# Weighting the returned rows at the end of a mixture-of-experts kernel: on one engine, or on three

**Trace summary.** One profiled execution on the slowest core, in us unless ns is written; L12 is line 12 of the kernel. 1 busy time (PEld: TensorE's weight loads), 2 busy tenths in 40 slices (PEclk: granted clock), 3 DMA queues, 4 the chain that ended last, 5 costly groups with the idle time before them and its releaser, 6 DMA issues. The chain is left out here.

```text
span 436.3 us, 7112 instructions
## 1 busy us (share of the span) xinstructions
PE 317.6 (73%) x1821; PEld 241.0 (55%) x1822; DVE 277.4 (64%) x1051; ACT 184.8 (42%) x398; POOL 187.0 (43%) x249
## 2 busy tenths in 40 slices
PE   3658999999772059999960499999961079999900
PEld 3656565468651047777750245445851079999900
DVE  3779786128888729999796981054978335545417
ACT  4669574337320018999780234122210034444400
POOL 3143140300577757777711441000777616766620
PEclk9969899999985559999985579999985579999965
DMA  8699550150111856766350029000145958787535
GB/s 279 251 384 371 191 199 0 33 161 0 33 54 51 152 130 166 208 189 187 94 186 11 0 78 307 2 1 0 45 128 183 181 183 264 260 273 257 182 120 173
DMA packets 50602, 65.04 MB, mean 149 GB/s; under 512 B 7332, under 2 KB 38481, under 8 KB 48512
## 3 DMA queue, kind: packets, MB, share of 16 engines
q1 hardware_dynamic: 31424, 38.51, 28.1%
q10 hardware_dynamic: 14400, 17.59, 13.4%
q0 software_dynamic: 4736, 8.47, 6.5%
HBM read 41.89 MB, written 12.94 MB: 126 GB/s over the span
## 5 line engine op out<-in xcount | busy, mean ns | idle before, releaser
L534 POOL DMA_INDIRECT expert_out<-slot_out,early x84 | 84.4, 1005 | 49.0 <-DVE early L1114 25.3
L520 POOL DMA_INDIRECT dispatched<-xmoe,pos x64 | 62.3, 974 | 89.1 <-DVE pos L988 70.8
L1369 PE MATMUL bank<-adjT,xagg 128*128 128x256 f32 (+1 forms) x248 | 90.3, 505 | 1.4 <-ACT xagg L793 0.8
L1369 PEld LDWEIGHTS bank<-adjT,xagg 128*128 128x128 f32 x248 | 46.4, 198 | 26.2 <-issue 22.2
L1284 PEld LDWEIGHTS bank<-ident,region 128*128 128x128 f32 x256 | 35.2, 160 | 34.6 <-issue 24.0
L1284 PE MATMUL bank<-ident,region 128*128 128x128 f32 x256 | 39.8, 306 | 18.3 <-DMA region<-in_adj_dram 15.2
L1398 PE MATMUL bank<-slotT,adjT 128*128 128x128 f32 x336 | 45.9, 281 | 0.0
L884 DVE TENSOR_SCALAR_CACHE_REDUCE hbuf<-region 128x2048 bf16<-128x2048 f32 x16 | 36.5, 2279 | 11.8 <-DMA region<-in_adj_dram 11.2
L1406 PE MATMUL bank<-ident,slot_in 128*128 128x128 f32 x84 | 24.3, 289 | 25.0 <-DMA slot_in<-dispatched 24.9
L1398 PEld LDWEIGHTS bank<-slotT,adjT 128*128 128x128 f32 x336 | 42.4, 198 | 0.0
L1037 DVE SCALAR_TENSOR_TENSOR adjT<-adjT 128x640 f32<-128x640 f32 (+1 forms) x45 | 40.6, 910 | 0.0
(11 more groups left out here) (174 smaller groups left out, 493.1 us busy)
## 6 DMA issues: line engine op xcount, KB each, us to landing
region<-in_adj_dram SPq DMA_DIRECT2D x16, 1024.0 KB, 6.0
adjT<-region ACTq DMA_DIRECT2D x42, 256.0 KB
slot_in<-dispatched SPq DMA_DIRECT2D x84, 65.0 KB, 2.1
region<-in_L_ffn_w_dram ACTq DMA_DIRECT2D x42, 128.0 KB
region<-in_L_ffn_w_dram SPq DMA_DIRECT2D x2, 2048.0 KB, 11.3
region<-expert_out SPq DMA_DIRECT2D x4, 512.0 KB, 5.6
adjT<-expert_out SPq DMA_DIRECT2D x4, 512.0 KB, 5.6
expert_out<-slot_out,early POOLq DMA_INDIRECT x84, 3.1
```

What stands on the lines that cost most here:

```text
L520: G.indirect_dma_start(out=dispatched, out_offset=bass.IndirectOffsetOnAxis(ap=pos[:, k, t:t + 1], axis=0), in_=xmoe[:, t, :], in_offset=N ...
L534: G.indirect_dma_start(out=expert_out, out_offset=bass.IndirectOffsetOnAxis(ap=early[:, s:s + 1], axis=0), in_=slot_out[:, h, :], in_offse ...
L1369: product = T.matmul(sum_bank(u), xagg[:, j, :], adjT[:, j, t0 * P:(t0 + n) * P], start=(j == 0), stop=last)
```

**Old kernel.**

| | us |
|---|---|
| time, median of 3 runs | 436.36 (434.47 to 439.34) |
| the profiled execution's own time | 438.12 |
| its span | 436.3 |
| VectorE (DVE) busy in it | 277.4 |
| ScalarE (ACT) busy in it | 184.8 |
| GpSimd (POOL) busy in it | 187.0 |

**Reference program.**

```python
    top_probs, top_idx = jax.lax.top_k(probs, 2)
    top_probs = top_probs / jnp.sum(top_probs, axis=-1, keepdims=True)
    dispatch = jnp.sum(jax.nn.one_hot(top_idx, n_experts, dtype=x.dtype) * top_probs[..., None], axis=-2)
    ...
    return jnp.einsum('bseo,bse->bso', expert_out, dispatch)
...
x = x + _L1_ffn_ref(...)
```

**Change tried.** ScalarE weights the second expert's rows in place, for all 16 tiles. GpSimd weights the first expert's rows in place for groups 2 and 3. VectorE weights and adds the first expert's rows of groups 0 and 1 as before, tile by tile; everything else it adds as whole groups of four tiles (128x512). Two semaphores carry the counts of weighted tiles; a semaphore that nothing used goes.

```diff
-        rstd_ready = sem("rstd_ready")
+        second_scaled = sem("second_scaled")
+        first_scaled = sem("first_scaled")
...
             return_rows(1)
+            for g in range(NG // 2, NG):
+                pool.wait_ge(tok_in[1][g], 16)
+                for t in range(g * GT, (g + 1) * GT):
+                    row = tok[1][:, t, 0, :]
+                    G.tensor_scalar(row, row, wrow[:, 0, t:t + 1], None, ALU.mult).then_inc(first_scaled, 1)
...
             beyond_main(act, more, one_more1)
+            for g in range(NG):
+                act.wait_ge(tok_in[1][g], 16)
+                for t in range(g * GT, (g + 1) * GT):
+                    row = tok[1][:, t, 1, :]
+                    nc.scalar.activation(row, row, ACT.Copy, scale=wrow[:, 1, t:t + 1]).then_inc(second_scaled, 1)
...
             for g in range(NG):
-                combine(1, g, xres)
+                dve.wait_ge(tok_in[1][g], 16)
+                x_part = xres[:, g * GT:(g + 1) * GT, :]
+                if g < NG // 2:
+                    for t in range(g * GT, (g + 1) * GT):
+                        steps.inc(V.scalar_tensor_tensor(out=xres[:, t, :], in0=tok[1][:, t, 0, :],
+                                                         scalar=wrow[:, 0, t:t + 1], in1=xres[:, t, :],
+                                                         op0=ALU.mult, op1=ALU.add))
+                else:
+                    dve.wait_ge(first_scaled, (g - NG // 2 + 1) * GT)
+                    steps.inc(V.tensor_tensor(x_part, x_part, tok[1][:, g * GT:(g + 1) * GT, 0, :], ALU.add))
+                steps.wait()
+                dve.wait_ge(second_scaled, (g + 1) * GT)
+                V.tensor_tensor(x_part, x_part, tok[1][:, g * GT:(g + 1) * GT, 1, :],
+                                ALU.add).then_inc(combined[1], 1)
```

**Estimate beforehand.** VectorE was taken to bound the tail, with the last group limited by the loads until about 428.7 us. Adds ending at 432.1 instead of 433.6 gave 436.4 - 1.5 = 434.9 us, between 432.6 and 437.2.

**Effect.** Change in run time: +0.82%.

The changed kernel takes 439.61 us (median of 42 runs, 436.34 to 442.28) against 436.76 for the kernel before in the same series (42 runs, 431.36 to 439.34): the medians lie 2.9 us apart. The ratio is 1.0082, 95% interval 1.0065 to 1.01, or 3.6 us. The ratio counts only fast runs, within 1.5% of the kernel's fastest, and one run of 431.36 us so leaves out the slower runs of the kernel before, which makes 3.6 us rather too much. The tails of the two traces differ by 3.0 us.

The account below looks back on a forecast made before the run.

Parts of the forecast that it names:

- VectorE's own work: In the tail, VectorE's work falls from 9.5 to 6.5 us: 8 operations of 0.30 us plus six adds of 0.69.
- 0.41 us a tile: ScalarE's weighting in the tail: 16 tiles at 0.41 us, 6.6 us in all, ending at 430.7 at the earliest.
- 0.44 us a tile: GpSimd's weighting in the tail: 0.44 us a tile, group 2 done at 429.0 and group 3 at 430.7.
- the sum: End of VectorE's adds: two of 0.69 us after the weighting at 430.7, so 432.1, 1.5 us earlier than 433.6.
- The store behind VectorE's last add: At the kernel's end: the store behind the last add stays, so the adds' 1.5 us shortens the whole kernel.
- The way to the other side: In the tail, memory shared with VectorE and loads slows GpSimd to twice its row: kernel about 438.4 us; no separate chance given.
- The expected 1.5 us: Whole kernel: 1.5 us faster, 0.35%, called of the size by which the three runs of before differ.

**Why the prediction was wrong.**

The prediction was 434.9 us, 1.5 us faster than before. Measured was 439.61 us, slower than before by 2.9 us (the medians) or 3.0 us (the two traces from the first load's issue on).

The main cause, 2.3 of the 3.0 us: the program ends only when every engine has run its closing drain, and GpSimd's drain ends 6.4 us after GpSimd's last instruction. Before, GpSimd was done at 418.4 us of the trace and drained at 424.8, unseen behind the loads and adds. The change gives GpSimd work until 431.8, so it drains until 438.2, while the last store had been waited for by 435.8. One 0.1 us instruction, put on GpSimd behind the last add of the kernel before and used by nobody, made that kernel 0.8% slower by itself (ratio 1.008, 1.0046 to 1.0114), with a drain that ended 4.0 us after SyncE was through. The other 0.7 us is VectorE waiting for GpSimd's weighted rows.

Step by step:

- VectorE's own work was to fall from 9.5 to 6.5 us: right. VectorE was busy for 6.49 us in the changed tail.
- ScalarE was to need 0.41 us a tile: a little high. Four tiles took 1.28 us, and ScalarE followed the loads, done at 428.8. VectorE waited for it once, for 0.24 us, in the first group.
- GpSimd was to need 0.44 us a tile, as in its earlier scaling: mis-sized. Eight tiles took 5.63 us in place of 3.5. So VectorE's last add came 10.24 us after the first landing, not 8.0 as the sum had it (432.1 - 424.1): 2.2 us, which turned the expected gain of 1.5 us into a loss of 0.7. About half of GpSimd's 2.1 us more is the operation itself: a tile took 0.59 us with VectorE idle, and with GpSimd writing to another tile rather than in place it still did. The other half, 1.0 us, came beside VectorE's adds: two tiles took 0.79 us, and the first, which started 0.06 us ahead of such an add, 1.16.
- The store behind VectorE's last add was to stay and set the end: this step failed. The store did stay (SyncE through 2.5 us after the last add, in both), but it no longer was the last thing. The prediction counted when engines are busy and what waits for data; it didn't ask when each engine could leave the program. This term was missing altogether, and it cost 2.3 to 2.4 us more.
- The way to the other side that was named, GpSimd slowed by VectorE and the loads using the same memory, did occur in part. GpSimd's eight tiles took 1.6 times what their row gave rather than twice, and only half of that excess came beside VectorE. The loads were no part of it: in a kernel in which GpSimd and VectorE had swapped groups, four tiles took 0.59 to 0.61 us each with VectorE idle and the loads still moving. That its 438.4 us lies near the 439.61 measured is luck, since it held the store to be the end. GpSimd's slow tiles, whatever the reason, account for the 0.7 us of loss in VectorE's part. In that kernel with the groups swapped, GpSimd was done 5.2 us after the first landing in place of 8.7 and its drain was hidden again; VectorE took the same 10.2 us, the trace's tail was 0.7 us longer than before, and the time could not be told from that of before (ratio 0.9999, 0.9962 to 1.0037).
- The expected 1.5 us were called of the size by which the three runs of before differ: those differ by 4.9 us, three times as much.

The idea of the change holds for ScalarE: with ScalarE weighting the second expert's rows and GpSimd left out, the kernel was 0.5% faster than before (ratio 0.995, 0.9919 to 0.9981), and VectorE ended 7.4 us after the first landing.

**What to carry to other kernels.**

Work put on an idle engine in a kernel's last microseconds is paid until that engine has left the program, not only until its result is ready: look up the drain at the end of each engine's program, and add it behind the engine's new last instruction. Here GpSimd was a free helper only as long as its 6.4 us of drain ended ahead of the last store, so until about 6.6 us before the end (the last drain ended 0.2 us ahead of it): done 7.8 us before the end, in the kernel with the groups swapped, its drain cost nothing. ScalarE has no such tail, its drain ending 0.04 us behind its last weighting. When a profile's last bytes and last busy engine lie well ahead of the span's end, ask for the closing lines; the busy tables don't show them.

**What the runs showed of the hardware.**

- GpSimd's closing drain ended 6.38 to 6.40 us after its last instruction in all six traces, whether that was a row transfer's issue, a weighting, or a memset of one column after 15.2 us of idle time. Its drain at the start of the program took 0.17 us. The other engines' closing drains were short: in the kernel before 7 ns on SyncE, 17 ns on VectorE, 118 ns on ScalarE and 327 ns on TensorE. The Trainium skill, "VectorE: DVE Perf Modes", section "The DRAIN you can't avoid", tells of boilerplate drains ahead of and behind a program, about 12 ns each on all five engines; the closing drains here come near that on SyncE and VectorE, GpSimd's 6.4 us do not, and here the measurement decides. What GpSimd does in this time no run shows. In all six kernels GpSimd had moved rows by its own transfers earlier, so whether the drain is as long without them is open too.
- GpSimd and VectorE slowed each other. GpSimd's weighting took 0.59 to 0.61 us with VectorE idle, 0.79 twice beside VectorE's adds of 128x512, and 1.16 when it started 0.06 us ahead of one. Those adds took 0.69 us alone, and 0.79 and 0.74 in the midst of GpSimd's work; the add that started right behind a weighting kept its 0.69 while the weighting took the 1.16. ScalarE's weighting beside both stayed at 384 to 402 ns. The Trainium skill, "SBUF — State Buffer", section "Who interferes with whom", states that a VectorE instruction with two inputs in SBUF contends with a GpSimd instruction that reads SBUF, and that ScalarE never waits for either: the traces agree.
- On ScalarE a weighting of 128x128 by one scalar took 385 ns, and four of them 1.28 us, against 484 ns for the form with a scale and a bias in the kernel before.
